# GpSimd takes the last four row places of the elimination in eight 32x32 leaves

**Trace summary.** One profiled execution on the slowest core, in us unless ns is written; L12 is line 12 of the kernel. 1 busy time (PEld: TensorE's weight loads), 2 busy tenths in 40 slices (PEclk: granted clock), 3 DMA queues, 4 the chain that ended last, 5 costly groups with the idle time before them and its releaser, 6 DMA issues.

```text
span 1052.7 us, 28813 instructions
## 1 busy us (share of the span) xinstructions
PE 922.2 (88%) x11675; PEld 711.1 (68%) x11675; DVE 785.5 (75%) x2864; ACT 543.7 (52%) x1096; POOL 304.3 (29%) x256
## 2 busy tenths in 40 slices
PE   4799999999999697597898747855899999999998
PEld 1467777777786576576896546645677777777766
DVE  6888788877769998896597979772665665665663
ACT  5678787878755344122343321101565565565673
POOL 4354445353411000000000000004755455455340
PEclk9899999999999898698999959777999999999999
DMA  5343547556327562254500000555434244243241
GB/s 152 81 113 109 139 132 200 141 120 151 113 94 211 159 165 68 55 133 123 163 9 3 5 3 5 164 121 141 112 82 109 71 104 108 71 107 94 41 80 60
DMA packets 170888, 108.30 MB, mean 103 GB/s; under 512 B 79360, under 2 KB 163712, under 8 KB 170112
## 3 DMA queue, kind: packets, MB, share of 16 engines
q1 hardware_dynamic: 153856, 89.62, 34.1%
q10 hardware_dynamic: 16896, 16.78, 5.1%
HBM read 44.96 MB, written 37.75 MB: 79 GB/s over the span
## 4 chain that ended last, share of the span: by engine, by line
PE 33%; DVE 15%; DMA 1%; issue 1%; ACT 1%; SPq 0%; POOL 0%; DVEq 0%; ACTq 0%
PE ldl_work L2070 10%; PE ldl_work L2058 10%; DVE lane_matrix L1166 4%; DVE ldl_rank_one L1159 4%; PE ldl_work L2042 3%; PE ldl_work L2025 1%; PE ldl_work L2012 1%; PE ldl_work L2026 1%; PE ldl_work L2033 1%; PE ldl_work L1652 1%; DVE ldl_odd_row L1148 1%; DVE lane_rows L1192 1%; DVE ldl_lane_dinv L1153 1%; DVE ldl_T_turned L1172 1%; DVE ldl_odd_product L1186 1%
## 5 line engine op out<-in xcount | busy, mean ns | idle before, releaser
L1823 POOL TENSOR_TENSOR T<-T,out_bv_rows 128x512 f32<-128x512 f32 x16 | 20.3, 1270 | 390.4 <-DMA out_bv_rows<-in_bqkv 383.5
L447 DVE TENSOR_TENSOR ffn_h_rest<-ffn_ps_h,ffn_h_high 128x512 f16<-128x512 f32 x128 | 86.5, 686 | 54.9 <-ACT ffn_ps_h L632 54.4
L631 ACT ACTIVATE ffn_h_high<-ffn_ps_h,b_columns 128x512 f16<-128x512 f32 x128 | 87.8, 686 | 63.9 <-PE ffn_ps_h L713 63.4
L2070 PE MATMUL ldl_work<-w_ternary,ldl_panels 128*128 128x256 f16 x512 | 118.2, 273 | 0.0
L727 PE MATMUL ffn_ps_y<-w_ternary,ffn_h_rest 128*128 128x256 f16 x512 | 117.8, 273 | 0.0
L727 PE MATMUL ffn_ps_y<-w_ternary,ffn_h_high 128*128 128x256 f16 x512 | 117.8, 273 | 0.0
L713 PE MATMUL ffn_ps_h<-ffn_xT_high,w_ternary 128*128 128x512 f16 x256 | 98.2, 384 | 9.2 <-DVE ffn_h_rest L447 9.1
L713 PE MATMUL ffn_ps_h<-ffn_xT_rest,w_ternary 128*128 128x512 f16 x256 | 98.0, 383 | 0.0
L2058 PE MATMUL ldl_work<-out_xT_high,w_ternary 128*128 128x512 f16 x256 | 97.0, 379 | 0.0
L2058 PE MATMUL ldl_work<-out_xT_rest,w_ternary 128*128 128x512 f16 x256 | 97.0, 379 | 0.0
L1971 ACT ACTIVATE ldl_work<-ldl_work,b_columns 128x512 f32<-128x512 f32 x128 | 84.1, 657 | 0.0
(11 more groups left out here) (220 smaller groups left out, 2354.8 us busy)
## 6 DMA issues: line engine op xcount, KB each, us to landing
ffn_x<-in_x SPq DMA_DIRECT2D x16, 512.0 KB, 4.4
x_scratch<-ffn_x_out ACTq DMA_DIRECT2D x16, 512.0 KB, 3.3
aT_scratch<-ffn_aT SPq DMA_DIRECT2D x16, 512.0 KB, 5.2
inv_aT<-aT_scratch SPq DMA_DIRECT2D x16, 512.0 KB, 5.3
T<-x_scratch SPq DMA_DIRECT2D x16, 512.0 KB, 3.9
uT_scratch<-ffn_uT SPq DMA_DIRECT2D x16, 256.0 KB, 5.4
inv_uT<-uT_scratch SPq DMA_DIRECT2D x16, 256.0 KB, 4.3
qT_scratch<-inv_qT SPq DMA_DIRECT2D x16, 256.0 KB, 3.9
```

What stands on the lines that cost most here:

```text
L447: nc.vector.tensor_tensor(hl[n % 2][:, f], ps_h[f % 3][:], hh[n % 2][:, f], ALU.subtract).then_inc(hl_done, 1)
L631: nc.scalar.activation(hh[n % 2][:, f], ps_h[f % 3][:], ACT.Gelu, bias=c.b1[:, f:f + 1])
L2070: ins = nc.tensor.matmul(ps_y[t % 2], part[k % 2][:, f, t * P:(t + 1) * P], c.w2[:, f], start=(f == 0 and part is hh), stop=(f == FC - 1 a ...
```

**Old kernel.**

| what | value |
| --- | --- |
| time, median of 2 runs | 1054.87 us (1053.78 to 1055.95) |
| the profiled execution: time, span | 1054.47 us, 1052.7 us |
| busy: PE, DVE, ACT, POOL | 922.2, 785.5, 543.7, 304.3 us |
| first leaf of `inv`: begins, ends | 313.8 us, 354.8 us |
| first leaf of `ldl`: begins, ends | 531.4 us, 570.1 us |
| PE idle before the product behind the first `inv` leaf, ended by DVE's `dinv_turned` | 3.96 us |
| POOL operations between 531 and 710 us | 0 |
| chain that ended last: PE, DVE | 33%, 15% of the span |

**Computes.**

```python
def step(carry, qkv):                      # scanned over the 1024 tokens
    A, M = carry                           # A starts as the identity, M as zero
    q, k, v = qkv
    s_t = jnp.sum(k * q, axis=-1, keepdims=True)
    u = k / (jnp.linalg.norm(k, axis=-1, keepdims=True) + EPS)
    Au = jnp.einsum('bij,bj->bi', A, u)
    denom = 1.0 + jnp.sum(u * Au, axis=-1, keepdims=True)
    A = A - jnp.einsum('bi,bj->bij', Au, Au) / denom[..., None]
    z = Au / denom
    M = M + jnp.einsum('bi,bj->bij', v, s_t * z)
    return (A, M), jnp.einsum('bij,bj->bi', M, q)

x = x + 0.5 * ffn(layernorm(x))
x = x + attn(layernorm(x))
x = x + 0.5 * ffn(layernorm(x))
```

**Patch.** The 16 row places are split. VectorE updates places up to 11 and GpSimd places 12 to 15, in the first 22 pivots of each leaf; from pivot 22 on VectorE updates all that are left, after a wait for GpSimd. [...] In the first factorisation its work stands behind all of the key work in GpSimd's program.

```diff
+BESIDE = 12
+BESIDE_PIVOTS = 22
...
+    product_beside = sb("rank_one_beside", [P, RW - BESIDE, W])
+    factors = sb("factors_beside", [P, RW - BESIDE])
...
+        def beside_leaf(r):
+            pool.wait_ge(taken, r + 1)
+            pool.wait_ge(lane_reset, r + 1)
+            rows = M[:, BESIDE:]
+            shape = [P, RW - BESIDE, W]
+            for j in range(BESIDE_PIVOTS):
+                row, inverse = pivot_at[r, j]
+                window = slice(j + 1, W + j + 1)
+                n = 3 * (BESIDE_PIVOTS * r + j)
+                pool.wait_ge(chain, max(row, inverse))
+                wait(pool, beside_chain, n)
+                nc.gpsimd.tensor_tensor(factors[:].unsqueeze(2), rows[:, :, j:j + 1],
+                                        dl[:, j:j + 1].unsqueeze(2).to_broadcast([P, RW - BESIDE, 1]), ALU.mult
+                                        ).then_inc(beside_chain, 1)
+                pool.wait_ge(beside_chain, n + 1)
+                nc.gpsimd.tensor_tensor(product_beside[:], factors[:].unsqueeze(2).to_broadcast(shape),
+                                        R[:, j:j + 1, window].to_broadcast(shape), ALU.mult
+                                        ).then_inc(beside_chain, 1)
+                pool.wait_ge(beside_chain, n + 2)
+                nc.gpsimd.tensor_tensor(rows[:, :, window], rows[:, :, window], product_beside[:], ALU.subtract
+                                        ).then_inc(beside_chain, 1)
...
+            def behind(j):
+                own = j // 2
+                last = BESIDE if own + 1 < BESIDE else RW
+                return M[:, own + 1:last], prod[:, own + 1:last], last - own - 1
...
             def multiply(j, row, updated):
-                own = j // 2
-                shape = [P, RW - own - 1, W]
+                rows, out, n = behind(j)
                 v.wait_ge(chain, max(row, updated))
+                if j == BESIDE_PIVOTS:
+                    v.wait_ge(beside_chain, 3 * BESIDE_PIVOTS * (r + 1))
...
             def _(pool):
                 keys.gpsimd(pool)
+                inverse.gpsimd(pool)
...
             def _(pool):
+                solution.gpsimd(pool)
                 outputs.gpsimd(pool)
```

More of the change, by code:

```diff
@@ L926, in factorise @@
     taken = sem("diagonal_taken")
+    beside_chain = sem("rows_beside_chain")
     filled = sem("filled")
@@ L1123, in sync, with gpsimd @@
                     sp.wait_ge(e.rows_in[q], 16)
+    pivot_at = {}
+    def gpsimd(pool):
+        def beside_leaf(r):
[19 more added lines that the diff above has]
+                                        ).then_inc(beside_chain, 1)
+        for r in range(NW):
+            beside_leaf(r)
     def vector(v):
@@ L1155, in multiply @@
             def multiply(j, row, updated):
-                own = j // 2
-                shape = [P, RW - own - 1, W]
+                rows, out, n = behind(j)
                 v.wait_ge(chain, max(row, updated))
+                if j == BESIDE_PIVOTS:
+                    v.wait_ge(beside_chain, 3 * BESIDE_PIVOTS * (r + 1))
                 return note(nc.vector.tensor_tensor(
-                    prod[:, own + 1:], M[:, own + 1:, j:j + 1].to_broadcast(shape),
-                    R[:, j:j + 1, j + 1:W + j + 1].to_broadcast(shape), ALU.mult))
+                    out, rows[:, :, j:j + 1].to_broadcast([P, n, W]),
+                    R[:, j:j + 1, j + 1:W + j + 1].to_broadcast([P, n, W]), ALU.mult))
             def subtract(j, product, inverse):
-                own, window = j // 2, slice(j + 1, W + j + 1)
+                rows, out, n = behind(j)
+                window = slice(j + 1, W + j + 1)
                 v.wait_ge(chain, max(product, inverse))
                 return note(nc.vector.scalar_tensor_tensor(
-                    out=M[:, own + 1:, window], in0=prod[:, own + 1:], scalar=dl[:, j:j + 1],
-                    in1=M[:, own + 1:, window], op0=ALU.mult, op1=ALU.subtract, reverse1=True))
+                    out=rows[:, :, window], in0=out, scalar=dl[:, j:j + 1], in1=rows[:, :, window],
+                    op0=ALU.mult, op1=ALU.subtract, reverse1=True))
             def turn_pair(j, row):
@@ L1183, in leaf @@
                 inverse = invert(j, even)
+                pivot_at[r, j] = even, inverse
                 after_pivot = slice(j + 1, W + j + 2)
@@ L1200, in leaf @@
                 inverse = invert(j + 1, odd)
+                pivot_at[r, j + 1] = odd, inverse
                 if last:
@@ L1557, in factorise @@
     e.emptied, e.half_emptied, e.all_emptied = emptied, half_emptied, len(fill_list)
-    e.sync, e.vector, e.scalar, e.tensor = sync, vector, scalar, tensor
+    e.sync, e.vector, e.scalar, e.tensor, e.gpsimd = sync, vector, scalar, tensor, gpsimd
     return e
@@ L2101, in keys_and_inverses @@
         sizes = {"Y": NW * NQ * P * 4, "raw": 16384, "Z": NQ * P * 4, "u": 14336, "q": 14336,
-                 "last": 31744 + 2048}
+                 "last": 31744 + 3072}
         at = nc.sbuf_base + -nc.sbuf_base % 32
```

**Predicted.** The prediction took VectorE's chain to set a leaf's pace, with GpSimd's slower chain setting it after the change. Its terms, +12 - 7 = +5 us and 7 us more for slowing, made 1066 us, range 1044 to 1090 us.

**Outcome.** Change in run time: +3.3%.

The changed kernel takes 1089.86 us (1088.73 to 1090.99) where the one before takes 1054.87 us: a ratio of 1.0334, with a 95% interval of 1.0303 to 1.0366. It is slower by 35 us. The profiled execution spans 1086.4 us (before: 1052.7 us).

What follows compares the result with a forecast made beforehand.

Steps and rivals of the forecast that it cites:

- +12 - 7 + 7: Whole kernel, in us: first leaf loses 12, seven other leaves gain 7, slowing beside VectorE in eight leaves adds 7.
- one sign of it: First leaf before the change: a small GpSimd operation took 0.29 us where the usual one is nearer 0.2 us.
- 3% of GpSimd's chain: All eight leaves: GpSimd's 28.8 us slowed by 3% beside VectorE, adding 7 us to the kernel.
- The first leaf: First leaf: GpSimd starts behind its key work, at 330.4 us, and ends at 359.2 us; the leaf loses 12 us.
- GpSimd's cost alone: Each of a leaf's first 22 pivots: operations of 0.20, 0.41 and 0.46 us plus three 0.08 us gaps, 1.31 us.
- GpSimd as the slower of the two: Up to pivot 22 of a leaf: GpSimd needs 28.8 us, VectorE about 24.1 us, so VectorE waits.
- the gain of 1.0 us a leaf: Seven later leaves: 29.86 us before, less GpSimd's 28.8 us and 0.1 us handover, gains 1.0 us each, not 5.7 us.
- The sum: Whole kernel: leaf changes added directly, +12 - 7 = +5 us, then 7 us more for slowing, making 1066 us.
- The strongest way to a faster kernel: GpSimd's 128-element operations at 0.35 us: pivot 1.14 us, seven leaves gain 4.7 us each, first loses 8 us; about 1030 us.

**Why the prediction was wrong.**

It forecast 1066 us, 11 us slower (its terms, +12 - 7 + 7 on 1054.87 us, add up to 1067 us); the kernel took 1089.86 us, 35 us slower, just inside the upper end of the range at 1090 us. The direction and most of the mechanism held, and one term was far too small: what the two engines cost each other. By the forecast, the first leaf would lose 13 us (12 us and its share of the slowing), and the seven others together would come out about even (7 us gained, 6 us lost by slowing). Measured, the first lost 14.25 us and the seven others 26.5 us together; 5.7 us came back elsewhere, which leaves the 35 us.

**The main cause, which the prediction mis-sized: the two engines slow each other where both read SBUF.** The prediction saw one sign of it, a GpSimd operation of 0.29 us beside VectorE instead of about 0.2 us, and allowed 3% of GpSimd's chain, 7 us in eight leaves. The 3% did not come from that sign: the same operation took 0.23 us at two other places of the kernel before (at 307.84 and 323.15 us), so this one was 26% longer. Measured, a GpSimd pivot takes 1.34 us while VectorE rests and 1.52 us on average over a leaf; over 22 pivots that is 33.4 us instead of 22 x 1.34 = 29.5 us, 3.9 us a leaf or about 13%. VectorE lost as well, 26.0 us for what takes it 23.0 us beside memsets. This turned a split that would have broken even into one that loses 3.7 to 4.0 us in each of seven leaves. With GpSimd's three operations replaced by memsets, which read nothing, and all waits kept, those leaves took 37.2 us instead of 42.4 us (1.8 us of it because the memsets are shorter by themselves), and the kernel 1059.34 us. With GpSimd working on tiles that nobody else used and VectorE doing the whole leaf without waiting, the leaves took 43.0 us instead of 38.7 us. Together these two show that what costs is GpSimd's reading operations running beside VectorE's, and not the semaphores, the shared data or the dependence. On VectorE's side only the operations with two inputs in SBUF grew. No run tells whether on GpSimd's side it is the reading or the arithmetic, as memsets have neither. The Trainium skill's page "SBUF — State Buffer", section "Who interferes with whom", states the rule: a VectorE instruction with two SBUF inputs contends with a GpSimd instruction that reads SBUF, and not with one that only writes it. By that rule the trace agrees: VectorE's two-input operations of 33 columns went from 196 to 250 ns and from 248 to 309 ns, its transposes and shuffles stayed, and beside memsets nothing grew.

**The first leaf: right in its mechanism, 2 us too small.** The prediction said that GpSimd would begin there only behind its key work, at about 330.4 us, end at 359.2 us, and lose 12 us. It began at 330.26 us, ended at 360.62 us, and the leaf, which also began 0.65 us earlier, grew by 14.25 us. With that leaf given back to VectorE alone the kernel took 1075.64 us, so it is 14.2 us of the 35 us.

**GpSimd's cost alone: nearly right.** The prediction scaled 0.20, 0.41 and 0.46 us and 0.08 us between dependent operations to 1.31 us a pivot. With VectorE at rest the operations took 0.20, 0.41 and 0.43 us, and a pivot 1.34 us. The 0.03 us are 0.7 us a leaf.

**GpSimd as the slower of the two: right, but the gain of 1.0 us a leaf was not there.** The prediction let VectorE's smaller operations bring it to pivot 22 after 24.1 us. It came after 27.4 us because it was slowed as well, and then waited 6.2 us more; beside memsets it came after 24.1 us, so the saving itself was sized rightly. Its own 3 us cost nothing here, as GpSimd was later still. The forecast interval of 28.8 us for GpSimd's chain was 33.4 us; the break-even was the 29.86 us that VectorE took alone before the change.

**The sum: 6 us too simple.** It took every microsecond of a leaf for one of the kernel. The eight leaves grew by 40.7 us, and the output stage began 34.1 us later. From the last leaf to its first product it was 14.4 us before and 11.1 us after: TensorE's own product behind the leaf took 5.04 us instead of 6.25 us, and the wait for a DMA behind it 5.75 us instead of 7.86 us. The stretches between the leaves shrank by 2.7 us in all, and the first leaf began 0.65 us earlier. Why these became shorter was not tested.

The strongest way to a faster kernel was 0.35 us for each of GpSimd's operations of 128 elements. They took 0.40 us at best, and 0.51 us on average beside VectorE.

**What to carry to other kernels.**

Before work is moved from VectorE to GpSimd, count how many of VectorE's operations at that time read two tensors from SBUF: expect both engines to slow down, here by 13% for GpSimd and by 3 us in 23 us for VectorE; VectorE's part is paid even if nobody waits for GpSimd. A two-way split pays only if the slower side is still ahead after that; here GpSimd needed 1.34 us a pivot alone and the break-even was 1.36 us (29.86 / 22), so there was nothing left to pay it from. Look also at what stands ahead of the new work in the helper engine's program: a queue that is busy with something else made one leaf in eight cost 14 us.

**What the runs showed that was not expected.**

The mutual slowing showed as longer durations of single operations and not as idle time, so no view of waits names it: a product of 33 columns lasted 0.20 us in most cases and up to 0.50 us when it met a GpSimd operation. The first pivot of a leaf was the worst: GpSimd's product took 0.78 to 0.79 us at the start of each of the seven later leaves, beside VectorE operations of 352 elements, and 0.41 us with VectorE at rest. And an engine whose results nobody used cost 30 us of kernel time (1084.82 against 1054.59 us, with GpSimd at work on tiles of its own in every leaf), nearly as much as the change itself.
